# A conditioned state-space layer on eight cores: prefix product in two column ranges, output tables on GpSimd, and a reordered TensorE stream around the feed-forward modulation

**Profile.** The page is one execution under the profiler, slowest core; times in us unless marked ns, Lnnn a source line. Parts: engine busy times, 40 slices in busy tenths (PEclk is TensorE's granted clock), DMA queues, the critical chain, the costliest instruction groups (busy, mean ns, idle before and its releaser), DMA issues.

```text
span 145.2 us, 2411 instructions; the slowest of 8 cores (144.0 to 145.2 us)
## 1 busy us (share of the span) xinstructions
PE 137.4 (95%) x858; PEld 114.4 (79%) x858; DVE 98.4 (68%) x263; ACT 74.0 (51%) x161; POOL 44.0 (30%) x77
## 2 busy tenths in 40 slices
PE   2998899999997999999999999999999999999992
PEld 2995444688325989989989999899899989989981
DVE  1889888989776799999998953835322117464292
ACT  4197708979215987778744546732322323432500
POOL 3271592400065396454333340000000029600000
PEclk9999999999999999999999999999999999999998
DMA  7799999999999999697006500000000140001204
GB/s 123 205 308 288 358 325 340 331 321 337 302 390 318 323 312 272 191 233 280 2 0 114 179 0 0 0 5 0 0 0 1 14 63 2 0 0 73 76 0 145
DMA packets 6540, 22.61 MB, mean 156 GB/s; under 512 B 768, under 2 KB 2304, under 8 KB 4736
## 3 DMA queue, kind: packets, MB, share of 16 engines
q1 hardware_dynamic: 6384, 22.32, 50.5%
q10 hardware_dynamic: 144, 0.13, 0.3%
HBM read 21.40 MB, written 1.05 MB: 155 GB/s over the span
## 4 chain that ended last, share of the span: by engine, by line
PE 66%; DMA 19%; SPq 7%; POOL 1%; ACT 1%; DVE 1%; issue 1%; DVEq 0%; POOLq 0%
DMA w_raw<-h_w 19%; PE bank L768 11%; PE bank L574 11%; PE bank L575 11%; PE bank L576 11%; PE bank L769 11%; PE bank L777 10%; SPq L382 3%; SPq L398 2%; SPq L393 1%; PE bank L732 1%; POOL w_lo L470 1%; ACT w_hi L854 0%; POOL rstd L551 0%; ACT u_hi L860 0%
## 5 line engine op out<-in xcount | busy, mean ns | idle before, releaser
L1035 DVE TENSOR_TENSOR h_lo<-bank,h_hi 128x256 fp32r<-128x256 f32 x30 | 12.6, 421 | 30.7 <-ACT h_hi L854 30.7
L768 PE MATMUL bank<-u_hi,w_hi 128*128 128x256 f32 x128 | 32.3, 285 | 0.6 <-ACT u_hi L860 0.5
L470 POOL TENSOR_TENSOR w_lo<-w_raw,w_hi 128x512 fp32r<-128x512 f32 x16 | 21.8, 1370 | 34.4 <-ACT w_hi L854 33.6
L769 PE MATMUL bank<-u_hi,w_lo 128*128 128x256 f32 x128 | 32.0, 283 | 0.0
L768 PEld LDWEIGHTS bank<-u_hi,w_hi 128*128 128x128 f32 x128 | 24.3, 190 | 2.5 <-issue 0.9
L769 PEld LDWEIGHTS bank<-u_hi,w_lo 128*128 128x128 f32 x128 | 24.4, 191 | 1.1
L854 ACT ACTIVATE h_hi<-bank 128x256 fp32r<-128x256 f32 x30 | 11.5, 384 | 26.4 <-PE bank L576 26.1
L574 PE MATMUL bank<-w_hi,h_hi 128*128 128x512 f32 x60 | 23.7, 395 | 0.0
L575 PE MATMUL bank<-w_lo,h_hi 128*128 128x512 f32 x60 | 23.7, 395 | 0.0
L576 PE MATMUL bank<-w_hi,h_lo 128*128 128x512 f32 x60 | 23.3, 389 | 0.0
L989 ACT ACTIVATE bank<-bank,small 128x256 f32<-128x256 f32 x32 | 14.3, 446 | 16.7 <-PE bank L777 16.6
(11 more groups left out here) (190 smaller groups left out, 201.6 us busy)
## 6 DMA issues: line engine op xcount, KB each, us to landing
mod_w<-h_mod SPq DMA_DIRECT2D x7, 1024.0 KB, 20.4
w_raw<-h_w SPq DMA_DIRECT2D x7, 1024.0 KB, 16.7
prefix<-h_prefix SPq DMA_DIRECT2D x4, 256.0 KB, 4.8
x<-h_x SPq DMA_DIRECT2D x4, 256.0 KB, 11.6
w_raw<-h_w SPq DMA_DIRECT2D x1, 768.0 KB, 30.2
out_y<-x SPq DMA_DIRECT2D x3, 256.0 KB, 2.0
b_raw<-h_b SPq DMA_DIRECT2D x1, 512.0 KB, 10.0
c_nat<-h_c SPq DMA_DIRECT2D x1, 512.0 KB, 17.8
```

What stands on the lines that cost most here:

```text
L470: return nc.gpsimd.tensor_tensor(o, a, b, ALU.subtract)
L768: nc.tensor.matmul(hidden(step), w1_hi[g][:, k, part], u_hi[:, k, tokens(step)], start=(j == 0), stop=False)
L769: nc.tensor.matmul(hidden(step), w1_lo[g][:, k, part], u_hi[:, k, tokens(step)], start=False, stop=False)
L1035: return nc.vector.tensor_tensor(o, a, b, op)
```

**Starting point.**

| | before |
|---|---|
| three executions | 163.02, 146.76 and 164.03 us |
| the profiled execution: time, span of its slowest core | 146.96 us, 145.2 us |
| spans of the eight cores | 144.0 to 145.2 us |
| TensorE matmul busy | 137.4 us (95%) |
| VectorE, ScalarE, GpSimd busy | 98.4, 74.0, 44.0 us |
| TensorE busy of 4.00 us, from 12, 16, 20 and 40 us | 3.53, 3.70, 4.00, 3.56 us |
| VectorE busy of 4.00 us, from 12, 16, 20, 24, 28 and 32 us | 3.38, 3.90, 3.66, 3.30, 3.43, 3.86 us |
| DMA share of the same stretches up to 52 us | 0.93 to 1.04 |
| granted TensorE clock, mean | 0.997 |

**Task.**

```python
def layer(y, t, Wm, bm, Lam_re, Lam_im, B, C, D_diag, log_step, Wc, bc, W1, b1, W2, b2):
    # y (4, 1024, 512), t (4, 512), 128 complex states, hidden width 2048
    mod = t @ Wm + bm
    shift_a, scale_a, gate_a, shift_ff, scale_ff, gate_ff = split(mod, 6)
    u = ln(y) * (1 + scale_a) + shift_a
    Lam_bar = exp(Lam * exp(log_step))
    B_bar = ((Lam_bar - 1) / Lam)[:, None] * B
    x_t = Lam_bar * x_(t-1) + B_bar @ u_t                 # associative scan over tokens
    y = y + gate_a * (2 * real(C @ x) + D_diag * u)
    scale_c, shift_c = split(t @ Wc + bc, 2)
    y_mod = (ln(y) * (1 + scale_c) + shift_c) * (1 + scale_ff) + shift_ff
    return y + gate_ff * (gelu(y_mod @ W1 + b1) @ W2 + b2)
```

**Change tried.**

- The prefix is loaded as two tiles, then A1's matrix and B, then its other two tiles. The first two tiles are normalized, turned and multiplied with B as columns 0 to 255, the other two as columns 256 to 511, with chunk 3 of the first range behind the turns of the last two tiles. Roots of the last two prefix tiles and of all four own tiles come from GpSimd's power instead of VectorE's chain. TensorE's transposes of the unit matrix ahead of the data go from 56 to 38. `cond` is spread by ScalarE from a column of `small` instead of being loaded.
- The phases of the angle grid move from GpSimd to VectorE, the output tables from ScalarE and VectorE to GpSimd. VectorE normalizes three of the own tiles, ScalarE one. S1's rows follow the whole prefix product.
- The second of the four feed-forward row rounds stands ahead of the C product. The last own B product (second half, imaginary part) had chunks 0 and 1 ahead of the skip products and 2 and 3 between the turns of y; now chunks 0 and 1 stand there and 2 and 3 behind the W1 products of steps 0 and 1. ScalarE's first high part of the hidden values, which lies in the memory of that product's input, waits for it.
- GpSimd's low part of the first W1 block comes behind the two roots of the second layer norm; the second block's no longer waits for the normalization.

```diff
-        BEFORE_DATA = 56
+        BEFORE_DATA = 38
         A1_BANKS, S1_BANKS, GATE_BANKS = ((0, 1), (2, 3)), (6, 7), (6, 7)
-        PRE_ON_VECTOR, X_ON_VECTOR, X_ON_SCALAR = range(HTILES, TILES), range(HTILES), range(HTILES, TILES)
+        X_ON_VECTOR, X_ON_SCALAR = (0, 1, 3), (2,)
+        PRE_TURN_BANKS = (6, 0)
         FF_ROW_BANK, FF_COL_BANK = 0, 1
...
-        def pre_bank(k):
-            return bank[KD + k]
+        def pre_chunk(h, k):
+            return bank[PRE_TURN_BANKS[h] + k // 2][:, (k % 2) * HTOK:(k % 2 + 1) * HTOK]
...
             sp.dma_start(small[:], small_in).then_inc(small_loaded, 16)
-            for i in range(TILES):
-                sp.dma_start(prefix[:, i], prefix_in[i]).then_inc(prefix_loaded[i], 16)
-            sp.dma_start(cond[:], cond_in).then_inc(cond_loaded, 16)
+            for i in range(HTILES):
+                load_prefix(i)
             load_mod(A1)
             sp.dma_start(b_raw[:], b_in).then_inc(b_loaded, 16)
+            for i in range(HTILES, TILES):
+                load_prefix(i)
             for i in range(TILES):
...
             ts(c(5), c(5), ROUND12, None, ALU.subtract)
-            ts(c(6), angle, turn, c(5), ALU.mult, ALU.subtract)
-
-
-            turns, whole = grid[:, 1], grid[:, 2]
-            side(nc.gpsimd.tensor_scalar(whole, n, c(5), ROUND, ALU.mult, ALU.add))
-            ts(turns, n, c(5))
-            ts(whole, whole, ROUND, None, ALU.subtract)
-            tt(turns, turns, whole, ALU.subtract)
-            ts(whole, n, c(6))
-            add(turns, turns, whole).then_inc(turns_ready, 1)
-
+            nc.gpsimd.tensor_scalar(c(6), angle, turn, c(5), ALU.mult, ALU.subtract).then_inc(turn_parts_ready, 1)
+
+            def root(tiles):
+
+                count = tiles.stop - tiles.start
+                raised = newton[:, 0, TILES:TILES + count]
+                ts(raised, moments[:, tiles, 1], EPS, None, ALU.add)
+                return nc.gpsimd.tensor_tensor(rstd[:, tiles], raised, exponent[:, 0:count], ALU.pow)
+
+            for n in range(HTILES):
+                pool.wait_ge(pre_moments_ready, n + 1)
+                if n:
+                    pool.wait_ge(pre_root_ready, n)
+                i = TILES + HTILES + n
+                root(slice(i, i + 1)).then_inc(pre_root_ready, 1)
             pool.wait_ge(series_ready, 1)
...
+            pool.wait_ge(pre_root_ready, HTILES)
+            pool.wait_ge(own_moments_ready, 1)
+            root(slice(0, TILES)).then_inc(own_root_ready, 1)
...
+            pool.wait_ge(angle_tables_ready, 2)
+            pool.wait_ge(gain_ready, 1)
+            side(nc.gpsimd.tensor_scalar(part_c[:], sin[:], GAIN_IM, None, ALU.mult, ALU.bypass))
+            then(nc.gpsimd.tensor_scalar(out_c[:], cos[:], GAIN_RE, None, ALU.mult, ALU.bypass))
+            side(sub(out_c[:], out_c[:], part_c[:]))
+            side(nc.gpsimd.tensor_scalar(part_s[:], cos[:], GAIN_IM, None, ALU.mult, ALU.bypass))
+            then(nc.gpsimd.tensor_scalar(out_s[:], sin[:], GAIN_RE, None, ALU.mult, ALU.bypass))
+            add(out_s[:], out_s[:], part_s[:]).then_inc(out_table_ready, 1)
...
-            pool.wait_ge(minus_im_ready, 1)
-            split_w1(0)
             for i in range(HTILES):
                 pool.wait_ge(y_moments_ready, i + 1)
-                raised = newton[:, 0, TILES + i:TILES + i + 1]
-                ts(raised, moments[:, 2 * TILES + i, 1:2], EPS, None, ALU.add)
-                nc.gpsimd.tensor_tensor(rstd[:, 2 * TILES + i:2 * TILES + i + 1], raised, exponent, ALU.pow)\
-                    .then_inc(y_root_ready, 1)
-            pool.wait_ge(y_normed, HTILES)
-            for f in range(1, W1_BEFORE_INPUT):
+                if i:
+                    pool.wait_ge(y_root_ready, i)
+                else:
+                    pool.wait_ge(own_root_ready, 1)
+                root(slice(2 * TILES + i, 2 * TILES + i + 1)).then_inc(y_root_ready, 1)
+            for f in range(W1_BEFORE_INPUT):
                 split_w1(f)
...
                 for k in range(KD):
-                    last = nc.tensor.transpose(dst(k)[:, tile(i)], src[:, i, tile(k)], unit)
-                last.then_inc(done, 1)
-
-            def pre_b_products(k):
-
+                    last = nc.tensor.transpose(pre_chunk(i // HTILES, k)[:, tile(i % HTILES)], prefix[:, i, tile(k)], unit)
+                last.then_inc(pre_turned, 1)
+
+            def pre_b_products(h, k):
+
+                pe.wait_ge(pre_u_ready, h * KD + k + 1)
                 for c in range(2):
-                    if (k, c) == (KD - 1, 1):
-                        pe.wait_ge(pre_u_ready, KD)
-                        mod_rows(S1, S1_BANKS[0], s1_rows_done)
-                    pe.wait_ge(pre_u_ready, max(k, c) + 1)
-                    last = nc.tensor.matmul(bank[PRE_B[c]][:], b_raw[:, k, c], pre_u[:, k],
+                    last = nc.tensor.matmul(bank[PRE_B[c]][:, half(h)], b_raw[:, k, c], pre_u[:, k, half(h)],
                                             start=(k == 0), stop=(k == KD - 1))
-                    if k == KD - 1:
+                    if (h, k) == (HALVES - 1, KD - 1):
                         last.then_inc(pre_b_done, 1)
...
             pe.wait_ge(small_loaded, 16)
             for n in range(BEFORE_DATA):
                 nc.tensor.transpose(bank[A1_BANKS[0][1]][:, tile(n % KD)], unit, unit)
-            pe.wait_ge(cond_loaded, 16)
-            for n, i in enumerate(PRE_ON_VECTOR):
-                pe.wait_ge(pre_late_normed, n + 1)
-                turn(pre_bank, prefix, i, pre_turned)
+            pe.wait_ge(pre_normed, 1)
+            turn_prefix(0)
+            pe.wait_ge(pre_scalar_normed, 1)
+            turn_prefix(1)
+            pe.wait_ge(cond_spread, 1)
             for n in range(2):
                 a1_rows(n)
-            pe.wait_ge(pre_normed, 1)
-            turn(pre_bank, prefix, 0, pre_turned)
-            a1_turn(0)
+            for n in range(2):
+                a1_turn(n)
+            pe.wait_ge(b_loaded, 16)
+            for k in range(KD - 1):
+                pre_b_products(0, k)
             pe.wait_ge(pre_normed, 2)
+            turn_prefix(HTILES)
+            pe.wait_ge(pre_normed, 3)
+            turn_prefix(HTILES + 1)
+            pre_b_products(0, KD - 1)
             for k in range(KD):
-                nc.tensor.transpose(pre_bank(k)[:, tile(1)], prefix[:, 1, tile(k)], unit).then_inc(pre_last_turned, 1)
-            a1_turn(1)
-            pe.wait_ge(b_loaded, 16)
-            for k in range(KD):
-                pre_b_products(k)
-            pe.wait_ge(a1_ready, 2)
-            pe.wait_ge(s1_rows_copied, 1)
-            turn_rows(S1_BANKS[1], s1_cols_turned)
+                pre_b_products(1, k)
+            mod_rows(S1, S1_BANKS[0], s1_rows_done)
+
             def turn_x(i):
                 for k in range(KD):
                     last = nc.tensor.transpose(x_turned_chunk(i // HTILES, k)[:, tile(i % HTILES)], y[:, i, tile(k)], unit)
                 last.then_inc(x_turned, 1)
-            for n, i in enumerate(X_ON_VECTOR):
+            for n in range(HTILES):
                 pe.wait_ge(x_late_normed, n + 1)
-                turn_x(i)
-            for n, i in enumerate(X_ON_SCALAR):
-                pe.wait_ge(x_normed, n + 1)
-                turn_x(i)
+                turn_x(X_ON_VECTOR[n])
+            pe.wait_ge(s1_rows_copied, 1)
+            turn_rows(S1_BANKS[1], s1_cols_turned)
+            pe.wait_ge(x_normed, 1)
+            turn_x(X_ON_SCALAR[0])
+            pe.wait_ge(x_late_normed, HTILES + 1)
+            turn_x(X_ON_VECTOR[HTILES])
             mod_rows(GA, GATE_BANKS[0], gate_rows_done)
             own_b_product(0, 0)
             pe.wait_ge(gate_rows_copied, 1)
@@ -734,23 +757,23 @@
...
-            own_b_product(1, 1, range(0, KD // 2))
+            pe.wait_ge(rotated_in, 1)
+            ff_modulations(range(1))
             for i in range(HTILES):
                 skip_product(i)
-            pe.wait_ge(rotated_in, 1)
-            ff_modulations(range(1))
+            ff_modulations(range(1, 2))
             pe.wait_ge(c_ready, 2)
             pe.wait_ge(states_ready, 1)
             for i in range(HTILES):
                 c_product(i, 0)
                 pe.wait_ge(minus_im_ready, 1)
                 c_product(i, 1)
-            ff_modulations(range(1, KD))
+            ff_modulations(range(2, KD))
             turn_y(0)
-            own_b_product(1, 1, range(KD // 2, KD - 1))
             ff_turn()
+            own_b_product(1, 1, range(1))
             turn_y(1)
-            own_b_product(1, 1, range(KD - 1, KD))
+            own_b_product(1, 1, range(1, 2))
             pe.wait_ge(cols_biased, 1)
...
             for step in range(LAG):
                 w1_low(step)
+            own_b_product(1, 1, range(2, KD))
             for i in range(HTILES, TILES):
                 skip_product(i)
...
```

(183 more changed lines are left out.)

**Effect.** The edit hardly moved the run time (+0.27%).

The changed kernel takes 147.5 us (median of 20 executions) against 146.8 to 147.5 us, median 147.1, for the undisturbed executions of the kernel before; the ratio is 1.0027, 95% interval 1.0015 to 1.004. It is a little slower, not faster.

What follows compares the result with a forecast made beforehand. Up to W1, TensorE's stream and nearly as tightly VectorE were taken as the bound, input transfers behind. 146.8 - 2.1 (front) - 0.9 (middle) + 0.8 (behind W1's start) = 144.6; predicted 144.7 us, range 142.8 to 146.7.

Steps and rivals of the forecast that it cites:

- The last term: Behind W1's start: moved half of own B adds 0.9 us, ScalarE's first high part waits; charged 0.8 us.
- The front: Prefix product and the S1 rows behind it: should end 2.1 us earlier than in the kernel before.
- the first prefix product: Start of the prefix product: estimated at about 12.8 us against 16.30, as the first range needs only two tiles.
- 1.4 us of gaps: Inside the prefix product: second range waits for statistics, GpSimd root and normalization, leaving gaps; end only 2.1 us earlier.
- 0.9 us of own B: Ahead of C: last own B work of 0.9 us leaves TensorE's stream; 0.9 us counted together with the roots.
- C to W1: Ahead of W1: GpSimd's first low block (1.29 us) no longer precedes the two roots; 0.9 us together with own B.
- strongest rival: Front: GpSimd and VectorE slow each other, new hand-overs hold the second range, no gain; about 147.5 us, no separate chance.
- The floor by the W1 block's landing: Ahead of W1: first 256 KB land at 40.27, remaining 768 KB near 42.7 us, limiting the gain to 0.9 us.
- granted clock: Whole kernel: TensorE's clock, 1.00 until then, could also drop in the new gaps; no size or chance given.

Runs made afterwards that it cites:

- The reorder alone: Only TensorE's reorder (second row round ahead of C, own B chunks behind W1's first steps) and ScalarE's wait, on the kernel before: 147.65 us, ratio 1.0047.
- the front alone: Changed kernel with TensorE's order behind own B, ScalarE's wait and GpSimd's W1 order as before: no ratio; undisturbed executions 147.72 and 148.0 us.

**Why the prediction was wrong.**

The prediction was 144.7 us, 2.1 us below the 146.8 it started from; the kernel took 147.5 us, 0.27% more than before. Its sum had three terms, to be read in the mean starts over the eight cores: 2.1 us won up to the first product of the own tokens with B (own B), 0.9 us won from there to the first W1 product, 0.8 us lost behind it. Measured were 0.84 us won, 0.52 us lost and 0.94 us lost. The last term was nearly right; the first was too large and the second had the wrong sign. The base was low as well: 146.8 us is the fastest undisturbed execution of the kernel before, the median is 147.1.

**The main cause.** The changed kernel puts the last two chunks of own B (0.88 us) behind the W1 products of steps 0 and 1, ahead of step 2, and lets ScalarE's first high part wait for them. That stretch already had its filler, the skip products of 1.0 us, so the chunks came on top: from the first W1 product to the first low hidden part it took 4.65 us instead of 3.71. Only 0.32 us had been won by then. With all chunks put back ahead of W1, where TensorE had waited for the normalization, and ScalarE's wait taken out, the kernel took 146.6 us, 0.9 us less than the changed one and 0.27% less than the kernel before. The reorder alone on the kernel before made it 0.47% slower (147.65 us). The prediction had this cost at 0.8 us and measured it is 0.94; what failed is what it was to be set against, 3.0 us of gain, of which 0.32 came.

**The front: 2.1 us forecast, 0.84 measured.** The step that failed is the start of the first prefix product, put at about 12.8 us, 3.5 us earlier; it came at 13.83 (mean, 16.16 before), 2.33 us earlier. What was allowed for behind it, 1.4 us of gaps, came out: 1.49 us were gone by the first own B product, mostly because the turns of the last two prefix tiles stood ahead of the product and now stand inside it, 1.41 us from 17.04 to 18.45 with a wait of 0.27 us for the GpSimd root and the normalization. The estimate of 12.8 stood without a sum. In the traces the first turn of the prefix starts at 10.02 us in the mean, 1.93 us earlier than before, and from it to the product, through A1's rows, their turns and ScalarE's scaling, it still takes 3.81 us (4.22 before).

**Own B to C: the freed time was filled.** I counted 0.9 us of own B as leaving the stream ahead of C and left out that a row round of 1.0 us takes its place (35.95 to 36.94 in the timeline after). C started 0.55 us earlier, less than own B's 0.84. With the reorder alone on the kernel before C came 0.34 us later. So 0.29 of the 0.52 us were lost here.

**C to W1: hardly anything to win from the roots, and a new collision.** The forecast took it as a gain that GpSimd's low part of the first W1 block no longer stands in front of the two roots of the second layer norm. That was read from the slowest core, where the block landed last: there the second normalization started 7.35 us behind C before the change. On the other seven cores it started 6.65 to 6.74 us behind C, and after the change on all eight 6.66, so the roots' new place won 0.10 us in the mean. With C's 0.55 the second normalization started 0.65 us earlier. But GpSimd began the low part at once, and the normalization took 1.41 us instead of 0.55, so the turn behind it came only 0.19 us earlier and W1 0.32; the other 0.23 us of the loss lie here. With GpSimd held back the normalization took 0.55 us and W1 started 0.85 us earlier, yet the time stayed at 147.42 us, as the low parts then ran beside the casts of the feed-forward input (1.20 us instead of 0.49). The Trainium skill, SBUF — State Buffer, section "Who interferes with whom", says that certain VectorE operations, `tensor_scalar` and casts among them, can need the port pair that GpSimd also uses, and that whoever comes first holds it for the whole instruction while the other stands still. The trace agrees that the two hinder each other: the same instruction ran 0.55 us with GpSimd idle and 1.41 us with its W1 low part beside it. That VectorE stood still for all of it is not shown: GpSimd's low part began 0.14 us earlier and took 1.27 us, and the normalization ended 0.28 us behind it, sooner than the 0.55 us it takes alone. The forecast had named this collision as its strongest rival, but for the front. There it does occur, the rotation's sums take 1.30 us instead of 0.76, and it cost nothing: with GpSimd's work on the output tables left out the scan came 0.58 us earlier and C 0.07 us, because TensorE's stream, not the states, sets C.

**The floor by the W1 block's landing** was named and is real, but lay elsewhere. I placed it at the 768 KB part near 42.7 us. It acts through the first 256 KB where GpSimd's low part stands ahead of the roots. In the kernel with the front alone and the old GpSimd order the first normalization started 2.35 to 2.37 us behind the start of that low part, on each of the twelve cores read in two traces. In the first of them W1's first product came at 46.33 us on four cores, against 46.39 before, though C came 0.6 us earlier; in the second it came at 47.00. Its two undisturbed executions took 147.72 and 148.0 us, so the front alone showed no gain, and what it is worth against the kernel before stays open. With own B ahead of W1 and the low parts held back, front and order together came to 146.37 us, 0.43% below the kernel before; how much of that is the front's is not shown.

The rival's time, 147.5 us, was met by luck: it had the front gaining nothing, where 0.84 us were won and lost again behind it, and named the granted clock as a further risk, which stayed at 0.998 and above.

**What to carry to other kernels.**

Filler work is worth moving only into a wait that is still empty: list each hole of the busy engine with its length and what already fills it, and count a chunk as free only up to the remainder. When a stream is to start earlier, add up the chain in front of it row by row instead of naming a start, and subtract the work that moves inside the stream. A wait read on the slowest core can be that core's alone: look at the others before it enters a sum as a gain. When work is taken out of a stretch, look at what the same change puts in. When GpSimd work is pulled forward, look at which VectorE operations of the critical chain it now runs beside; holding it back helps only if the next ones in the chain are not hit instead.

**What the runs showed of the hardware.**

- A VectorE `tensor_scalar` of 128x512 took 0.55 us alone and 1.41 us beside GpSimd's `tensor_tensor` of 128x512; two casts of 128x256 took 0.49 and, beside the same, 1.20 us; two sums of 128x256 took 0.76 us and, beside GpSimd's `tensor_tensor` of 128x256, 1.30 us.
- The same output-table product of 128x256 took 0.94 us on GpSimd and, as a ScalarE activation, 0.50 us. A GpSimd power of 128x1 took 0.57 us, one of 128x4 1.05 us.
- VectorE could start on the first input of about 98 KB between 2.65 and 3.52 us on the eight cores of one execution, and with the shorter front all later starts on a core followed it: the span of the slowest core contains this scatter.
- With a copy on ScalarE ahead of its first gelu, the timeline has two table loads, 1.28 us at 0.73 and again at 3.85 us; the kernel before, without the copy, has one. Both stand ahead of work that had to wait until 7.27 anyway.
